# Two layers of cross attention and feed-forward on one core: in the first attention, the f16 copy of one unit in six is made by DVE in place of ScalarE

### What is the reference?

```python
x = x + L0_xattn(layernorm(x), ctx)      # 16 batches, 112 queries, 375 keys, 16 heads of 16
x = x + L0_ffn(layernorm(x))             # mixture of 8 experts, top 2, and a dense one
x = x + L1_xattn(layernorm(x), ctx)      # 16 heads of 64
x = x + L1_ffn(layernorm(x))

# L0_xattn, the part that the change touches:
Q = l2norm(query @ Wq + bq);  K = l2norm(key @ Wk + bk);  V = value @ Wv + bv
scores = einsum('bhqd,bhkd->bhqk', Q, K) * HEAD_DIM ** -0.5
attn = softmax(scores)
out = einsum('bhqk,bhkd->bhqd', attn, V) @ Wo + bo
```

### What was edited?

In every batch, unit 2 has its f16 copy made by DVE, right before its lo part. ScalarE makes the exponential of that unit and goes on to unit 3. A new semaphore orders the copy and the subtraction on DVE, and the counts of the semaphore of ScalarE's copies are recomputed for five copies a batch.

```diff
+        DVE_HI = 2
+
+        def act_hi(n):
+            return n // UNITS * (UNITS - 1) + n % UNITS + (n % UNITS < DVE_HI)
...
                 def unit(b, u, k):          # DVE
                     n = b * UNITS + k
-                    dve.wait_ge(s["p_hi"], n + 1)
+                    if k == DVE_HI:
+                        dve.wait_ge(s["exps"], n + 1)
+                        v.tensor_copy(unit_part(pp[u][0], k), ps_p(k)).then_inc(s["p_hi_dve"], 1)
+                        dve.wait_ge(s["p_hi_dve"], b + 1)
+                    else:
+                        dve.wait_ge(s["p_hi"], act_hi(n))
                     v.tensor_tensor(unit_part(pp[u][1], k), ps_p(k), unit_part(pp[u][0], k),
                                     ALU.subtract).then_inc(s["p_lo"], 1)
...
                     nc.scalar.activation(ps_p(k), ps_p(k), ACT.Exp, scale=HD0 ** -0.5).then_inc(s["exps"], 1)
-                    act.wait_ge(s["exps"], n + 1)
-                    nc.scalar.activation(unit_part(pp[u][0], k), ps_p(k), ACT.Copy).then_inc(s["p_hi"], 1)
+                    if k != DVE_HI:
+                        act.wait_ge(s["exps"], n + 1)
+                        nc.scalar.activation(unit_part(pp[u][0], k), ps_p(k), ACT.Copy).then_inc(s["p_hi"], 1)
```

More of the change, by code:

```diff
@@ L665, in attention0_heads @@
     names = ("normed", "transposed", "t_hi", "t_lo", "masked", "scores", "exps", "p_hi", "p_lo", "pv", "o",
-             "o_transposed", "o_hi", "o_lo", "y", "z", "zb", "measured", "padded")
+             "o_transposed", "o_hi", "o_lo", "y", "z", "zb", "measured", "padded", "p_hi_dve")
     s = {n: g.sem(f"{name}_{n}") for n in names}
```

### What does the profiler show before the change?

How to read it: one execution, slowest core, us unless ns; L and a number is a source line. 1 busy time by engine, 2 the same in 40 slices (tenths; PEclk the granted TensorE clock), 3 DMA queues, 4 the chain that set the end, 5 groups by cost and what they waited for, 6 DMA issues and landing times. The chain is left out here.

```text
span 1794.3 us, 35656 instructions
## 1 busy us (share of the span) xinstructions
PE 1328.9 (74%) x12358; PEld 1033.9 (58%) x12359; DVE 1138.4 (63%) x2044; ACT 995.6 (55%) x2164; POOL 352.1 (20%) x398
## 2 busy tenths in 40 slices
PE   4777667844587899993278998988989899753554
PEld 3445444533476788883147776766767677631434
DVE  5667566765565333333557776766767677579885
ACT  3588358841565555551246665665656566545441
POOL 1334143430710000004400000000000000015664
PEclk9878676755689899997589999999999999965777
DMA  5000200004653111112523332222222232010001
GB/s 149 18 19 28 78 19 19 28 10 150 195 180 113 59 47 47 47 47 64 150 54 67 70 78 58 55 55 55 55 55 57 60 66 58 16 50 0 1 1 41
DMA packets 113740, 108.42 MB, mean 60 GB/s; under 512 B 39829, under 2 KB 102034, under 8 KB 112994
## 3 DMA queue, kind: packets, MB, share of 16 engines
q1 hardware_dynamic: 110530, 99.11, 20.9%
q0 software_dynamic: 3072, 7.34, 1.2%
HBM read 51.66 MB, written 16.52 MB: 38 GB/s over the span
## 5 line engine op out<-in xcount | busy, mean ns | idle before, releaser
L1762 PE MATMUL psum<-ident,a_p 112*125 112x112 f32 x768 | 145.2, 299 | 60.7 <-DVE a_pT_lo L1918 37.2
L1865 ACT ACTIVATE a_pT_hi<-psum 125x336 f16<-125x336 f32 x256 | 115.5, 451 | 101.7 <-PE psum L1762 94.8
L1918 DVE TENSOR_TENSOR a_pT_lo<-psum,a_pT_hi 125x336 f16<-125x336 f32 x256 | 128.9, 504 | 54.6 <-ACT a_pT_hi L1865 50.0
L728 DVE TENSOR_TENSOR a0h_pp_lo<-psum,a0h_pp_hi 125x896 f16<-125x896 f32 x96 | 104.6, 1090 | 73.1 <-ACT a0h_pp_hi L800 72.9
L1762 PEld LDWEIGHTS psum<-ident,a_p 112*125 112x125 f32 x768 | 106.1, 192 | 68.6 <-issue 35.7
L1857 ACT ACTIVATE a_p<-psum,a_max 112x375 f32<-112x375 f32 x256 | 145.3, 568 | 0.3 <-DVE a_max L1913 0.3
L1674 POOL TENSOR_TENSOR a_base<-xs,a_bo 112x256 f32<-112x256 f32 x16 | 13.7, 854 | 600.6 <-DVE xs L1946 600.6
L1421 ACT ACTIVATE m_xn<-psum,m_b 128x256 f32<-128x256 f32 x168 | 69.5, 464 | 100.8 <-PE psum L1354 100.8
L1489 DVE TENSOR_TENSOR m_h_lo<-m_xn,m_h_hi 128x512 f16<-128x512 f32 x84 | 58.2, 692 | 97.3 <-ACT m_h_hi L1427 97.3
L1913 DVE TENSOR_REDUCE a_max<-psum 112x2 f32<-112x750 f32 x128 | 118.9, 930 | 0.6 <-PE psum L1753 0.6
L798 ACT ACTIVATE psum<-psum 125x896 f32<-125x896 f32 x96 | 87.2, 908 | 25.0 <-PE psum L900 24.7
(11 more groups left out here) (313 smaller groups left out, 4585.2 us busy)
## 6 DMA issues: line engine op xcount, KB each, us to landing
a_kd<-a_kT_hi SPq DMA_DIRECT2D x128, 187.5 KB, 3.8
m_raw<-m_w_in SPq DMA_DIRECT2D x36, 512.0 KB, 3.6
a0h_vb<-a_v SPq DMA_DIRECT2D x16, 386.7 KB
a0kv_ctx<-ctx_in SPq DMA_DIRECT2D x16, 375.0 KB, 7.7
a_ctx<-ctx_in SPq DMA_DIRECT2D x16, 375.0 KB, 4.0
m_rows<-zeros SPq DMA_DIRECT2D x1, 5376.0 KB, 20.3
m_xn<-m_rows SPq DMA_DIRECT2D x21, 256.0 KB, 2.7
m_outs<-m_raw SPq DMA_DIRECT2D x21, 256.0 KB, 2.1
```

The source lines that it names most:

```text
L728: v.tensor_tensor(unit_part(pp[u][1], k), ps_p(k), unit_part(pp[u][0], k), ALU.subtract).then_inc(s["p_lo"], 1)
L1762: last = nc.tensor.transpose(ps_pt[:, t * NQ:(t + 1) * NQ], pf[h % P_BUFS][:, t * KW:(t + 1) * KW], g.ident[0:NQ, 0:NQ])
L1865: nc.scalar.activation(pT[h % 2][0][:, 0:KT * NQ], ps_pt, ACT.Copy).then_inc(s["p_hi"], 1)
L1918: v.tensor_tensor(pT[h % 2][1][:, 0:KT * NQ], ps_pt, pT[h % 2][0][:, 0:KT * NQ], ALU.subtract).then_inc(s["p_lo"], 1)
```

### How long did it take before?

| | |
|---|---|
| Time, median of 3 runs | 1798.36 us (1797.86 to 1803.71) |
| Profiled execution: its time, its span | 1795.99 us, 1794.3 us |
| TensorE (PE) busy | 1328.9 us, 74% of the span |
| DVE busy | 1138.4 us, 63% |
| ScalarE (ACT) busy | 995.6 us, 55% |
| Mean granted TensorE clock | 0.847 |
| Exponential, L798 | x96, 87.2 us, 908 ns each |
| f16 copy, L800 | x96, 88.0 us, 917 ns each |
| lo part, L728 | x96, 104.6 us, 1090 ns each |

### What did the forecast say?

The prediction took the ring over two PSUM buffers, through unit 2's low part on DVE, as the bound. A 0.3 us delay in some 11 of 14 steady batches, less fill effects, gave about 3 us: 1801.5 us, range 1796.5 to 1806.

### What happened to the run time?

The kernel needs nearly the same time, 0.26% more.

The changed kernel takes 1802.89 us (median of 22 runs, 1796.86 to 1806.74), against 1798.05 us for the kernel before (22 runs, 1791.17 to 1803.71). The ratio is 1.0026, with a 95% interval of 1.0014 to 1.0038: slower by 4.7 us, within 2.5 to 6.8 us. (A ratio is estimated from all runs, and is not exactly the quotient of two medians.) A single execution of either kernel scatters by more than that, so the totals of one trace don't show the difference; what the trace shows is where the operations of one unit went.

A forecast was written before the change was run, and what follows sets the result against it.

The forecast's parts named there:

- a small loss: Whole kernel: about 3 us slower, 0.17%; chance 0.66 of staying within 0.3%, 0.24 of slower by over 0.3%.
- DVE can't start the copy when the exponential ends: Unit 2 on DVE: exponential ends at 325.10, DVE busy until 325.42, so the low part starts 0.3 us later.
- The term that was too small: DVE's new copy of unit 2's 896 columns out of PSUM, estimated at 1.0 us.
- The low part is on the path: TensorE waits 0.21 us for unit 2's low part, with no such wait afterwards in the batch, so its end matters.
- ScalarE's saving is not used: ScalarE loses 0.92 us of copy, but its next exponential waits for scores that hang on unit 1's unmoved low part.
- 0.3 us in eleven of fourteen batches, next to nothing in the others, and 0.3 us back while the ring fills: Sum over steady batches, near nothing where the exponential comes late, perhaps 0.3 us back in two fills: about 3 us slower.
- The way to the other side: DVE's copy takes only 0.7 us, TensorE's 0.21 us wait goes, kernel ends at about 1796 us; no separate chance given.

### Why the prediction of a small loss was right

**The cause, outright.** Each of the six units of a batch goes from scores on TensorE to the exponential on ScalarE, the f16 copy, and the low part on DVE; then TensorE may write the scores of the unit after next. The change is slower because DVE makes unit 2's low part (the subtraction) later, and TensorE's next scores in the same PSUM banks, and with them the batch, wait for it. DVE is often still in the low part of unit 1 when the new copy could start, and its copy is longer than ScalarE's. With TensorE's idle time filled by dummy products, in both kernels, so that its clock is nearly steady, the low part came 0.35 us later and the batch took 13.23 us with the change and 12.88 us without it; the two kernels took 1782.42 and 1776.06 us. Without dummy products the change cost 4.7 us (medians 1798.05 and 1802.89 us, ratio 1.0026, interval 1.0014 to 1.0038).

**DVE can't start the copy when the exponential ends.** The prediction had DVE in unit 1's low part until after the exponential's end, and the low part of unit 2 0.3 us later. In the traces with dummy products the exponential ends at 339.92 and the copy starts at 340.14, when DVE is through with unit 1: a wait of 0.22 us, 0.19 more than the 0.03 us that ScalarE had. The copy then takes 1.08 us where ScalarE took 0.92: 0.16 us. Together 0.35 us. The term that was too small is the copy: 1.0 us was estimated, 1.08 measured, the duration of the subtraction of as many columns (1.09). The Trainium skill ("VectorE: DVE Perf Modes", section "Why PSUM operands drop a tier") says that an f32 operand in PSUM holds DVE to its one-element rate. The trace fits that, with 1.08 us for one input and 1.09 for two, but no run made the copy from SBUF to show PSUM's part in it.

**The low part is on the path.** Right, but not by the reason given, that no other wait for a low part follows in the batch. With dummy products one does: TensorE waits 0.34 us for unit 4's low part ahead of the next batch's first scores, a wait that is not there without the change. So the delay goes on through unit 4's exponential, copy and low part. With one more DVE operation ahead of unit 2's low part, and all of ScalarE's copies kept, the low part came 1.07 us later and the batch was 1.06 us longer.

**ScalarE's saving is not used.** The prediction gave nothing for the copy that ScalarE no longer makes. Right. With dummy products its wait for the scores of unit 3 went from 0.23 to 1.18 us; those scores wait for the low part of unit 1, which the change doesn't move.

**0.3 us in eleven of fourteen batches, next to nothing in the others, and 0.3 us back while the ring fills.** This step failed. In the changed kernel's own trace unit 2's low part starts 2.23 to 2.26 us after the start of its exponential in 9 of the 16 batches, and 2.06 or 2.07 us after it in the other 7; before the change it was 1.88 to 1.90 us in all of them. So nine batches have some 0.37 us more, and seven have 0.18 us, about the longer copy alone, since DVE was free or just coming free when the exponential ended. One of the seven (exponential of unit 2, the copy, its low part):

```profile
148.50 0.90 ACT L808 ACTIVATE psum<-psum 125x896 f32<-125x896 f32 x1 [0.48 <-PE psum L911]
149.44 1.09 DVE L734 CAST a0h_pp_hi<-psum 125x896 f16<-125x896 f32 x1 [0.21 <-ACT psum L808]
150.57 1.09 DVE L738 TENSOR_TENSOR a0h_pp_lo<-psum,a0h_pp_hi 125x896 f16<-125x896 f32 x1
```

And the first batch of each half, in which the ring fills, gives nothing back: from ScalarE's second to its third copy of transposed keys and queries, the stretch that holds it, the halves took 18.11 and 18.12 us before and 18.28 and 18.29 us after, 0.17 us more each. The delays add up to 4.6 us (9 x 0.37 + 7 x 0.18), beside the 4.7 us measured; the predicted 3 us was low, and also inside the measured interval of 2.5 to 6.8 us. That 4.6 and 4.7 us meet is in part luck: that each delay passes whole into the time is shown for the steady batches with dummy products, and not for the kernel without them.

**The way to the other side.** It was a DVE copy of only 0.7 us. By these times it would have put unit 2's low part back at its old place, an estimate (340.14 + 0.7 + 0.03 us, against 339.02 + 1.88). The copy took 1.08 us.

**What the clock has to do with it.** In the kernel without dummy products the granted clock is 0.77 of full speed in the first half of the heads and changes level inside the batches, so single batches last 13.2 to 14.9 us before and 13.5 to 14.9 us after, and do not show 0.35 us. The loss itself is not made by the clock, since it is there in full when the clock is held up. How far the clock adds to it or takes from it in the kernel without dummy products was not separated: the 4.7 us there and the 6.4 us with them (ratios to before 0.9897 and 0.9937, each known to 0.2%) can't be told apart.

**Place, not engine.** With the copy of unit 4 on DVE in place of unit 2's the kernel took 1793.20 us against 1792.67 before (ratio 1.0002, 0.9987 to 1.0016). There DVE is idle or just coming free when the exponential ends. With dummy products this made unit 4's low part 0.18 us later and the batch 0.08 us longer, against 0.35 us for both with unit 2.

### What carries over to other kernels?

In a ring of engines, moving an operation from the busier engine to the idler one costs time where the receiver is still busy at that moment of the cycle, and the giver's saving is idle time where its next input isn't ready; busy shares (here ScalarE's 92.65 of 112 us in the heads against DVE's 74.96) tell neither. Neither of the two places tried made this kernel faster. Read off the timeline where the receiver stands when the input becomes ready, add the difference of the two engines' durations, and ask whether the giver's next operation has its input. When a clock that changes level blurs differences of a few tenths of a microsecond per cycle, fill the idle time in both kernels and compare those.

### What did the runs show of the hardware?

Dummy products in TensorE's waits made the whole kernel 1% faster (1776.06 against 1792.67 us, ratio 0.9897): the granted clock of the first half of the heads rose from 0.77 to 0.94, and batches that had lasted 13.2 to 14.9 us took a steady 12.88 us. The Trainium skill ("TensorE: Matmul & The Clock Gate", section "What's actually happening") says that the lower clock is the default and activity releases it; the trace agrees, with 0.94 where TensorE had the more to do. The 16.6 us gained are more than the 5 to 10 us expected.

A DVE subtraction with both inputs in SBUF took 1.09 us when GpSimd was idle, and 1.24 to 1.80 us when it started during the first of two GpSimd multiplications of SBUF tiles. In all twelve batches where this happened it ended 0.94 or 0.95 us after that multiplication did, whenever it had started, and the second multiplication took 2.53 instead of 1.69 us. (GpSimd's times in a profile are rough.) The subtraction with an input in PSUM took its 1.09 us beside the same GpSimd work. The Trainium skill ("VectorE: DVE Perf Modes", section "Two Vector instructions with no wait between them") says, as a model, that a DVE operation with two SBUF inputs reads one of them through an interface shared with GpSimd; this trace fits that.
